# GpSimd's bias adds of a retention tile wait for the scores of the tile's third and fourth slice

## The chip, the cores and the metric

The kernel runs on one core of one Trainium2 chip. The metric is the device time of one launch in microseconds (us); a time of a kernel is the median of its runs. Engines: TensorE (PE, its weight loads PEld), VectorE (DVE), ScalarE (ACT), GpSimd (POOL), SyncE (SP, which issues DMAs).

## The reference

The input is x, 4 sequences of 1024 tokens of 256 features, float32. Three stages add to it:

```python
x = x + 0.5 * ffn(layernorm(x))       # mixture of 15 experts, top 2 of 16, plus a shared gated branch
x = x + attn(layernorm(x))            # two layers of retention, below
x = x + 0.5 * ffn(layernorm(x))       # the same weights again

def attn(x):                          # as (4, 1024, 256), retention over the tokens of a sequence
    for i in range(2):
        p = layer_norm(x, ln1_g[i], ln1_b[i]) @ proj_w[i] + proj_b[i]
        q, k, v, xo = split(p, 4)     # 16 heads of 16
        scores = einsum('bhld,bhmd->bhlm', q, k) * D        # D: causal decay per head
        ret = einsum('bhlm,bhmd->bhld', scores, v)
        ret = (ret * silu(xo)) @ reto_w[i] + reto_b[i]
        x = x + ret
        h = layer_norm(x, ln2_g[i], ln2_b[i])
        x = x + gelu(h @ ffn1_w[i] + ffn1_b[i]) @ ffn2_w[i] + ffn2_b[i]
    return layer_norm(x, lnf_g, lnf_b)
```

The stage that matters here is the middle one, and in it the two biases `reto_b` and `ffn2_b`, which are added to the residual x.

## The kernel before

The 4096 tokens are 32 columns of 128 tokens; x lies in SBUF for the whole launch (`x_sb`, in the retention code `h_sb`). A retention tile is 512 tokens, so a layer has 8 tiles and the two layers have 16, numbered 0 to 15 through both. A sequence is two tiles, so an odd tile goes on from the state that the even one left. A tile has four slices of 128 tokens (c = 0 to 3).

The program of each engine is written out by hand as a list of steps, one per tile, and the engines are tied by semaphores that count up. In step a, TensorE works on the retention of tile a slice by slice: it turns the slice's keys (`turn_keys`, line 2516, which waits until VectorE has updated the state for the slice before), makes the scores of the next slice (`scores`, 2505, four quads of a bank each, each quad counted in `scores_done`), puts in part of the first feed-forward product of tile b = a-1 (`feed_in`, lines 83 to 85), and multiplies masked scores with values and state (`retain`, 2530 and 2537) and keys with values (`outer`, 2548). After the four slices come the second feed-forward product of tile b, the output projection of tile a, and the projections of tile a+1.

VectorE masks the scores: `masked(a, c)` is four instructions of 128x512 (line 2221) that read the scores in PSUM and the mask `past` in SBUF; the first of them waits for the first quad, `scores_done` at NQ * (SUB * a.n + c) + 1, where NQ = SUB = 4. In the loop over the slices, round c masks slice c+1. Then `update_state` (2241 for the first slice of an even tile; 2243 and twice 2246 for all others but the last slice of an odd tile) makes the new state, and `gate_result` (2233) the gated result. Line 2246 reads the old state and `fresh`, both in SBUF. Then VectorE makes the low halves of the activations of tile b (`low_feed`, 2252), and later in the step normalises tiles to come (2154).

GpSimd has per step, in this order: `add_bias(a, 0)` (adds `reto_b` to tile a in place, 128x1024, line 2067, after a 128x1 instruction, line 2071), in steps 7, 8 and 9 one or two pieces of the next layer's weights to split (2041), the low half of the gated result (2059), of the input of tile a+1 (2051), in layer 1 the final norm of tile a-2, the widened queries of tile a+1 (2046), the low half of the feed-forward input of tile a (2055), and `add_bias(a, 1)` (adds `ffn2_b`). `add_bias(a, 0)` waits until VectorE has read tile a for its norm (`xn_done`), which happens two steps earlier; `add_bias(a, 1)` waits for the second norm of tile a (`xn2_done`), on which the instruction before it rests as well. In step 15 an add of the same shape to `near_old` (2096) follows `add_bias(15, 0)`.

Who needs the biases: `add_retention(a)` (2266) waits for `based`, that is `add_bias(a, 0)`; `add_feed(b)` (2275) in the step after waits for `fed`, that is `add_bias(b, 1)`; both come after the four slices of a step. SyncE waits for `based` and `fed` of tile 7 before it loads the second layer's biases.

At the opening, beside the first steps, the first stage's last pieces run on all engines (lines 402 to 427 and 1468 to 1545).

Of the kernel before, what the change touches and what calls it, by code (L numbers as in the profile page):

```python
# [30 lines left out]
SUB = TILE // P  # L31
# [14 lines left out]
NQ = P // QUAD  # L46
# [53 lines left out]
def run(program):  # L100
    for _ in program:
        pass
# [1629 lines left out]
def whole(n):  # L1732
    return Tile(n, n % NT, n // NT, n // 2, n % 2)


def after(a, by):

    if isinstance(a.n, int):
        return whole(a.n + by)
    return Tile(a.n + by, a.at + by, a.layer, None, None)  # L1740


def retention(nc, h_sb, ident, eps, ins, x_dram, home, first_moe, next_moe, held, x_stored):

    tag = "l"
    with ExitStack() as ctx:
# [5 lines left out]
        def sem(name):  # L1752
            sems.append(nc.alloc_semaphore(f"{tag}_{name}"))
            return sems[-1]
# [29 lines left out]
        with ExitStack() as shared:  # L1784
# [18 lines left out]
        based, fed, bias_in = sem("based"), sem("fed"), [sem(f"bias_in{i}") for i in range(2)]  # L1803
        xn0_done, xn_done, xn2_done = sem("xn0_done"), sem("xn_done"), sem("xn2_done")
# [5 lines left out]
        scores_done, probs_done, kturn_done, ks_done = (  # L1810
            sem("scores_done"), sem("probs_done"), sem("kturn_done"), sem("ks_done"))
# [51 lines left out]
        def finishes(b):  # L1863

            return b is not None and not (isinstance(b.n, int) and b.n <= NT) and b.layer == NL - 1

        def is_number(a, n):

            return isinstance(a.n, int) and a.n == n
# [19 lines left out]
        with nc.Block() as block:  # L1889

            @block.sync
            def _(sp):
                def load(kind):
                    for n in kind:
                        w, _, _, src = pieces[n]
                        sp.dma_start(w, src).then_inc(weight_in[n], 16)

                view = x_dram.rearrange("(t s p) d -> t p s d", s=SUB, p=P)
                first_moe.sync(sp)
                sp.dma_start(x_old[:, :, :], view[0]).then_inc(x_old_in, 16)  # L1900
                sp.wait_ge(x_stored, 16 * X_STORES)
                sp.wait_ge(proj_done, BLOCKS * NT)
                load(PROJ)
                sp.wait_ge(based, NT)
                sp.dma_start(bias[:, 0, :], broadcast(ins["reto_b"][1])).then_inc(bias_in[0], 16)
                sp.wait_ge(reto_done, NT)
                load(RETO)
                sp.wait_ge(fed, NT)
                sp.dma_start(bias[:, 1, :], broadcast(ins["ffn2_b"][1])).then_inc(bias_in[1], 16)
                sp.wait_ge(ffn1_done, KF * NT)  # L1910
                load(FFN1)
                sp.wait_ge(ffn2_done, NT)
                load(FFN2)
                moe = next_moe.sync(sp)
                next(moe)
                for t in range(1, NT - 2):
                    sp.wait_ge(final_done, t)
                    sp.dma_start(x_old[:, :, :], view[t]).then_inc(x_old_in, 16)
                sp.wait_ge(v_done, 2 * (final.n + 1))
                sp.wait_ge(k_done, KD * (final.n + 1))  # L1920
                sp.dma_start(near_old[:, :, :], view[NT - 2]).then_inc(near_old_in, 16)
                next(moe)
                next(moe)
                sp.wait_ge(bT_done, final.n + 1)
                sp.dma_start(last_old[:, :, :], view[NT - 1]).then_inc(last_old_in, 16)
                run(moe)
# [109 lines left out]
            @block.gpsimd  # L2036
            def _(pool):
                def split_piece(n):
                    pool.wait_ge(w_hi_done, WEIGHT_PIECES + n + 1)
                    w, hi, lo, _ = pieces[n]  # L2040
                    pool.tensor_tensor(lo, w, hi.bitcast(F32), ALU.subtract).then_inc(w_lo_done, 1)

                def widen_queries(a):
                    for g in range(KD):
                        pool.wait_ge(q_done, KD * a.n + g + 1)
                        pool.tensor_tensor(q_wide[:, g, :, :], q[:, g, :].unsqueeze(1).broadcast_to([P, PH, TILE]),  # L2046
                                           pair_mask[:, :].unsqueeze(2).broadcast_to([P, PH, TILE]), ALU.mult).then_inc(wide_q_done, 1)

                def low_a(t):
                    pool.wait_ge(a_hi_done, t.n + 1)  # L2050
                    pool.tensor_tensor(a_lo[:, :, :], full[:, :, :], a_hi[:, :, :].bitcast(F32), ALU.subtract).then_inc(a_lo_done, 1)

                def low_b(t):
                    pool.wait_ge(b_hi_done, t.n + 1)
                    pool.tensor_tensor(b_lo[:, :, :], full[:, :, :], b_hi[:, :, :].bitcast(F32), ALU.subtract).then_inc(b_lo_done, 1)

                def low_gated(t):
                    pool.wait_ge(g_hi_done, t.n + 1)
                    pool.tensor_tensor(g_lo[:, :, :], gated[:, :, :], g_hi[:, :, :].bitcast(F32), ALU.subtract).then_inc(g_lo_done, 1)  # L2059

                def add_bias(t, row, read, done):
                    tile = h_sb[:, bass.ds(t.at * SUB, SUB), :]
                    pool.wait_ge(read, t.n + 1)
                    if is_number(t, NT):
                        pool.wait_ge(bias_in[row], 16)
                    carry(4 + row)
                    pool.tensor_tensor(tile, tile, bias[:, row:row + 1, :].broadcast_to([P, SUB, D]), ALU.add).then_inc(done, 1)  # L2067

                def carry(k):

                    pool.tensor_tensor(pool_carrier[:, k:k + 1], norm1[:, 0, 0, 0:1], norm1[:, 0, 1, 0:1], ALU.mult)

                def finish(b):

                    tile = h_sb[:, bass.ds(b.at * SUB, SUB), :]
                    pool.wait_ge(xf_done, b.at + 1)
                    carry(0)
                    pool.tensor_tensor(tile, tile, normf[:, 0:1, :].broadcast_to([P, SUB, D]), ALU.mult).then_inc(scaled, 1)
                    pool.wait_ge(scaled, b.at + 1)
                    carry(1)  # L2080
                    pool.tensor_tensor(tile, tile, normf[:, 1:2, :].broadcast_to([P, SUB, D]), ALU.add).then_inc(shifted, 1)
                    pool.wait_ge(shifted, b.at + 1)
                    carry(2)
                    pool.wait_ge(x_old_in, 16 * (b.at + 1))
                    carry(3)
                    pool.tensor_tensor(tile, tile, x_old[:, :, :], ALU.add).then_inc(final_done, 1)

                def step(a):
                    b, more = around(a)
                    if a is None:  # L2090
                        run(moe)
                        return
                    add_bias(a, 0, xn_done, based)
                    if more == 0:
                        pool.wait_ge(near_old_in, 16)
                        pool.tensor_tensor(near_old[:, :, :], near_old[:, :, :], normf[:, 1:2, :].broadcast_to([P, SUB, D]),
                                           ALU.add).then_inc(near_old_done, 1)
                        next(moe)
                    for n, kind in ((NT - 1, PROJ), (NT, RETO), (NT + 1, FFN2)):
                        if is_number(a, n):  # L2100
                            for piece in kind:
                                split_piece(piece)
                    low_gated(a)
                    if more:
                        low_a(after(a, 1))
                    if finishes(b):
                        finish(after(b, -1))
                    if more:
                        widen_queries(after(a, 1))
                    if is_number(a, NT):  # L2110
                        for piece in FFN1:
                            split_piece(piece)
                    if more:
                        low_b(a)
                    add_bias(a, 1, xn2_done, fed)

                moe = next_moe.gpsimd(pool)
                next(moe)
                opening = first_moe.gpsimd(pool)
                next(opening)  # L2120
                widen_queries(whole(0))
                run(opening)
                pool.memset(v_wide[:, :, :, :, :], 0.0).then_inc(wide_zero, 1)
                steps(pool, step)

            @block.vector
# [649 lines left out]
```

## Time and profile before

| | |
|---|---|
| median of 3 runs | 1406.06 us (1405.97 to 1408.61) |
| the profiled execution, first to last instruction | 1579.5 us |
| its mean granted TensorE clock | 0.932 |
| busy in it: PE, DVE, ACT, POOL | 1351.4, 1011.0, 614.6, 571.9 us |
| retention (about 340 to 1240 us): PE, DVE, ACT, POOL busy of 900 us | 869.29, 702.09, 347.68, 339.20 us |
| bias adds (line 2067) | 32, 2.376 to 2.486 us each |

The profile is of one execution, which was longer than the timed runs. Times in it are counted from its first instruction. A row of the timeline is an instruction, or several alike one after the other (xN), with its start, its length, and in square brackets how long the engine had been idle before it and what ended that.

### The profile page before, as it was taken

What the parts mean: (1) busy time and instruction counts of PE and PEld (TensorE: products, weight loads), DVE (VectorE), ACT (ScalarE), POOL (GpSimd) and SP (SyncE); (2) the same over time, 40 slices, a digit from 0 to 9 for tenths busy, and PEclk for the clock granted to TensorE, in tenths of its full rate; (3) what the DMA queues carried; (4) which work ended last, traced back from release to release, by engine and by line L of the source; (5) the groups of instructions that cost most, each with busy time, mean ns of one, the idle gap of its engine ahead of it and who ended that gap; (6) DMA issues with size and microseconds to landing.
All of it is one profiled execution on the core that took longest, in us unless ns stands there. A gap on an engine that the chain in (4) does not pass through costs nothing.

```text
span 1579.5 us, 30698 instructions
## 1 busy us (share of the span) xinstructions
PE 1351.4 (86%) x11824; PEld 1104.9 (70%) x11824; DVE 1011.0 (64%) x2391; ACT 614.6 (39%) x1034; POOL 571.9 (36%) x460
## 2 busy tenths in 40 slices
PE   6871968876999999999998999999999676496885
PEld 3461968644788888888886888888887446496753
DVE  5661536658977877777768778797787453253623
ACT  5630635422333433343344334424455262263410
POOL 0726033352342323224424443364343704304252
PEclk9975979989999999999999999999999788698998
DMA  9963559650000000000010000000002463355542
GB/s 326 372 213 122 174 175 321 206 190 23 28 2 2 1 2 1 1 2 32 8 58 1 1 15 2 15 15 14 2 28 89 167 229 131 124 181 171 156 150 90
DMA packets 113867, 151.63 MB, mean 96 GB/s; under 512 B 12224, under 2 KB 96192, under 8 KB 113728
## 3 DMA queue, kind: packets, MB, share of 16 engines
q1 hardware_dynamic: 99328, 114.02, 21.8%
q0 software_dynamic: 12288, 33.57, 6.6%
q8 instruction: 99, 1.62, 0.4%
q10 hardware_dynamic: 2112, 2.10, 0.4%
q14 instruction: 40, 0.33, 0.1%
HBM read 78.21 MB, written 71.43 MB: 95 GB/s over the span
## 4 chain that ended last, share of the span: by engine, by line
PE 53%; DVE 16%; another core or an unknown queue 8%; issue 2%; ACT 2%; POOL 0%; DVEq 0%; ACTq 0%
PE l_w_ps L83 8%; PE l_w_ps L85 7%; PE l_w_ps L84 7%; DVE l_probs L2221 4%; PE l_banks L2505 3%; PE l_rm_ps L2537 2%; PE l_banks L83 2%; PE l_banks L84 2%; PE l_banks L85 2%; DVE l_f_lo L2252 2%; PE l_rm_ps L2530 2%; DVE l_full L2174 1%; PE b_gu_ps L83 1%; PE b_t_ps L1284 1%
## 5 line engine op out<-in xcount | busy, mean ns | idle before, releaser
L2221 DVE TENSOR_TENSOR l_probs<-l_banks,l_past 128x512 f32<-128x512 f32 x256 | 160.1, 684 | 29.8 <-PE l_banks L2505 29.7
L1964 ACT ACTIVATE l_act_f<-l_w_ps,l_ffn_b 128x512 f32<-128x512 f32 x120 | 82.7, 690 | 169.0 <-PE l_w_ps L85 163.9
L83 PE MATMUL l_w_ps<-l_w_hi,l_f_hi 128*128 128x256 f32 x496 | 143.6, 290 | 2.6 <-DVE l_f_lo L2252 2.4
L84 PE MATMUL l_w_ps<-l_w_lo,l_f_hi 128*128 128x256 f32 x496 | 139.6, 281 | 0.0
L85 PE MATMUL l_w_ps<-l_w_hi,l_f_lo 128*128 128x256 f32 x496 | 139.5, 281 | 0.0
L2059 POOL TENSOR_TENSOR l_g_lo<-l_q,l_g_hi 128x1024 fp32r<-128x1024 f32 x16 | 39.1, 2447 | 266.9 <-ACT l_g_hi L1955 266.9
L813 POOL DMA_INDIRECT b_picked<-rows,b_pos_i x64 | 61.1, 955 | 137.4 <-DMA rows<-b_yb 88.5
L83 PE MATMUL l_w_ps<-l_b_hi,l_w_hi 128*128 128x512 f32 x240 | 102.2, 426 | 0.3 <-ACT l_f_hi L1965 0.3
L83 PEld LDWEIGHTS l_w_ps<-l_w_hi,l_f_hi 128*128 128x128 f32 x496 | 93.3, 188 | 8.8 <-issue 8.7
L2252 DVE TENSOR_TENSOR l_f_lo<-l_act_f,l_f_hi 128x512 fp32r<-128x512 f32 x128 | 85.9, 703 | 18.5 <-ACT l_f_hi L1965 18.4
L2046 POOL TENSOR_TENSOR l_q_wide<-l_q,l_pair_mask 128x1024 f32<-128x1024 f32 x32 | 60.1, 1899 | 103.7 <-DVE l_q L2189 100.0
L804 POOL DMA_INDIRECT rows<-a_xn,a_pos_i x64 | 66.3, 1036 | 83.9 <-DVE a_pos_i L969 64.9
L85 PE MATMUL l_w_ps<-l_b_hi,l_w_lo 128*128 128x512 f32 x240 | 94.7, 394 | 0.0
L84 PE MATMUL l_w_ps<-l_b_lo,l_w_hi 128*128 128x512 f32 x240 | 94.5, 394 | 0.0
L84 PEld LDWEIGHTS l_w_ps<-l_w_lo,l_f_hi 128*128 128x128 f32 x496 | 93.5, 188 | 0.0
L85 PEld LDWEIGHTS l_w_ps<-l_w_hi,l_f_lo 128*128 128x128 f32 x496 | 93.4, 188 | 0.0
L1965 ACT ACTIVATE l_f_hi<-l_w_ps,l_ffn_b 128x512 fp32r<-128x512 f32 x120 | 81.8, 681 | 0.0
L1943 ACT ACTIVATE l_std<-l_mv,eps 128x4 f32<-128x4 f32 x47 | 13.6, 298 | 174.4 <-DVE l_mv L2144 170.7
L2537 PE MATMUL l_rm_ps<-l_probs,l_v_wide 128*32 128x128 f32 x2048 | 78.9, 275 | 2.8 <-DVE l_v_wide L2210 2.8
L2067 POOL TENSOR_TENSOR x_sb<-x_sb,l_bias 128x1024 f32<-128x1024 f32 x32 | 77.2, 2414 | 0.0
L2505 PE MATMUL l_banks<-l_q_wide,l_kT 32*128 32x256 f32 x1024 | 74.2, 401 | 1.0 <-POOL l_q_wide L2046 1.0
L2154 DVE TENSOR_SCALAR l_xn<-x_sb,l_mv,l_rstd 128x256 f32<-128x256 f32 x128 | 69.8, 606 | 1.2
(432 smaller groups left out, 4053.0 us busy)
## 6 DMA issues: line engine op xcount, KB each, us to landing
rows<-a_zeros SPq DMA_DIRECT2D x14, 1024.0 KB, 10.7
a_xb<-rows SPq DMA_DIRECT2D x46, 256.0 KB
rows<-a_yb SPq DMA_DIRECT2D x46, 256.0 KB
b_xb<-rows SPq DMA_DIRECT2D x46, 256.0 KB
rows<-b_yb SPq DMA_DIRECT2D x46, 256.0 KB
a_w_in<-in_moe_w SPq DMA_DIRECT2D x15, 384.0 KB, 10.2
low_dram<-a_w_lo SPq DMA_DIRECT2D x15, 384.0 KB
b_w_lo<-low_dram SPq DMA_DIRECT2D x15, 384.0 KB
```

Source lines behind the costliest of these rows:

```text
L83: tensor.matmul(out, w_hi, x_hi, start=start, stop=False)
L84: tensor.matmul(out, w_hi, x_lo, start=False, stop=False)
L85: return tensor.matmul(out, w_lo, x_hi, start=False, stop=stop)
L804: pool.indirect_dma_start(own_rows[b], bass.IndirectOffsetOnAxis(ap=pos_i[:, b, k, c:c + 1], axis=0), normal(START[b] + c), None).then_inc ...
L1964: nc.scalar.activation(act_f[:, f, :], hidden_ps(b, f), ACT.Gelu, bias=ffn1_b[:, b.layer, f:f + 1]).then_inc(act_done, 1)
L1965: nc.scalar.activation(f_hi[:, f, :], hidden_ps(b, f), ACT.Gelu, bias=ffn1_b[:, b.layer, f:f + 1]).then_inc(f_hi_done, 1)
L2067: pool.tensor_tensor(tile, tile, bias[:, row:row + 1, :].broadcast_to([P, SUB, D]), ALU.add).then_inc(done, 1)
L2154: last = dve.tensor_scalar(dst(s), tile_of(t, s), mv[:, s, 0:1], rstd[:, s:s + 1], ALU.subtract, ALU.mult)
L2221: dve.tensor_tensor(probs[c % 2][:, r * w:(r + 1) * w].rearrange("p (h n) -> p h n", n=P), banks[:, r, :].rearrange("p (h n) -> p h n", n= ...
L2252: dve.tensor_tensor(f_lo[:, f, :], act_f[:, f, :], f_hi[:, f, :].bitcast(F32), ALU.subtract).then_inc(f_lo_done, 1)
L2505: last = pe.matmul(banks[:, r, g * PH * P:(g + 1) * PH * P], kT[rows, g, t], q_wide[rows, g, :, t], start=True, stop=True)
L2537: last = pe.matmul(ret_ps[r * QUAD:(r + 1) * QUAD, g * P:(g + 1) * P], v_wide[:, c, g * NQ + r, i:i + PH, :].rearrange("p i x -> p (i x)") ...
```

## The change

`add_bias` gets one more argument, `tile_now`. Where that is given, GpSimd waits, besides for the read, for the scores of a slice of `tile_now`: of the fourth slice (index 3) for `add_bias(a, 0)`, whose `tile_now` is tile a itself, and of the third (index 2) for `add_bias(a, 1)`, whose `tile_now` is the next tile a+1. The count is that of the slice's first quad, the same for which VectorE's first mask of that slice waits. `add_bias(15, 1)` has no tile after it and is left as it was.

```diff
-                def add_bias(t, row, read, done):
+                def add_bias(t, row, read, done, tile_now):
                     tile = h_sb[:, bass.ds(t.at * SUB, SUB), :]
                     pool.wait_ge(read, t.n + 1)
+                    if tile_now is not None:
+                        pool.wait_ge(scores_done, NQ * (SUB * tile_now.n + 3 - row) + 1)
                     if is_number(t, NT):
                         pool.wait_ge(bias_in[row], 16)
                     carry(4 + row)
...
-                    add_bias(a, 0, xn_done, based)
+                    add_bias(a, 0, xn_done, based, a)
...
-                    add_bias(a, 1, xn2_done, fed)
+                    add_bias(a, 1, xn2_done, fed, after(a, 1) if more else None)
```

No instruction changes its place in an engine's list; only waits are added. GpSimd's list before, from the end of step 0 into step 1 (low half of the feed-forward input, both bias adds each behind its 128x1 instruction, low half of the gated result). Semaphores are shared between stages and carry the name of the first that used them: a_picked_in5 is here `xn2_done`, a_picked_in4 is `xn_done`.

```order
L2055 TENSOR_TENSOR l_b_lo<-l_full,l_b_hi 128x1024 [waits l_b_hi_done]
L2071 TENSOR_TENSOR l_pool_carrier<-l_norm 128x1 [waits a_picked_in5]
L2067 TENSOR_TENSOR x_sb<-x_sb,l_bias 128x1024
L2071 TENSOR_TENSOR l_pool_carrier<-l_norm 128x1 [waits a_picked_in4]
L2067 TENSOR_TENSOR x_sb<-x_sb,l_bias 128x1024
L2059 TENSOR_TENSOR l_g_lo<-l_q,l_g_hi 128x1024 [waits l_g_hi_done]
```

The same place of GpSimd's list in the changed kernel, where the lines of `add_bias` are two further down:

```order
L2055 TENSOR_TENSOR l_b_lo<-l_full,l_b_hi 128x1024 [waits l_b_hi_done]
L2073 TENSOR_TENSOR l_pool_carrier<-l_norm 128x1 [waits l_scores_done,a_picked_in5]
L2069 TENSOR_TENSOR x_sb<-x_sb,l_bias 128x1024
L2073 TENSOR_TENSOR l_pool_carrier<-l_norm 128x1 [waits l_scores_done,a_picked_in4]
L2069 TENSOR_TENSOR x_sb<-x_sb,l_bias 128x1024
L2059 TENSOR_TENSOR l_g_lo<-l_q,l_g_hi 128x1024 [waits l_g_hi_done]
```

The order is the same; both 128x1 instructions, and so the adds behind them, now wait for `scores_done` too.

## Rows read from the trace of the kernel before

**Rows 1.** Windows: PE, PEld, DVE, ACT, POOL busy us (instructions), granted clock, DMA share, GB/s
```profile
1240.00:1580.00 340.00, 240.84 (x1399) 187.33 (x1398) 136.80 (x309) 121.26 (x243) 111.95 (x117) 0.85 0.47 150
400.00:1170.00 770.00, 756.08 (x8024) 637.30 (x8022) 595.43 (x1382) 291.58 (x425) 291.03 (x176) 1.00 0.04 12
```
**Rows 2.** Waits from 340 to 1240 us: total us, times, longest
```profile
PE l_rm_ps L2516 <- DVE l_state L2246: 8.2, 9, 2.7
```
**Rows 3.** Timeline of VectorE in step 7 (an odd tile)
```profile
735.88 0.99 DVE L2246 SCALAR_TENSOR_TENSOR l_state<-l_state,l_state_decay,l_fresh 128x128 f32<-128x128 f32 x2
...
738.52 2.48 DVE L2221 TENSOR_TENSOR l_probs<-l_banks,l_past 128x512 f32<-128x512 f32 x4 [0.70 <-PE l_banks L2505]
...
741.37 0.61 DVE L2246 SCALAR_TENSOR_TENSOR l_state<-l_state,l_state_decay,l_fresh 128x128 f32<-128x128 f32 x2
...
744.68 2.48 DVE L2221 TENSOR_TENSOR l_probs<-l_banks,l_past 128x512 f32<-128x512 f32 x4 [0.70 <-PE l_banks L2505]
...
754.54 1.82 DVE L2252 TENSOR_TENSOR l_f_lo<-l_act_f,l_f_hi 128x512 fp32r<-128x512 f32 x1 [1.41 <-ACT l_f_hi L1965]
```
**Rows 4.** Timeline of GpSimd in step 7
```profile
734.05 2.41 POOL L2067 TENSOR_TENSOR x_sb<-x_sb,l_bias 128x1024 f32<-128x1024 f32 x1
...
736.61 2.48 POOL L2067 TENSOR_TENSOR x_sb<-x_sb,l_bias 128x1024 f32<-128x1024 f32 x1
745.63 2.40 POOL L2041 TENSOR_TENSOR l_wp_lo<-l_wp,l_wp_hi 128x1024 fp32r<-128x1024 f32 x1 [6.54 <-ACT l_wp_hi L1938]
```
**Rows 5.** Timeline of TensorE in step 7
```profile
735.85 0.40 PE L85 MATMUL l_w_ps<-l_b_hi,l_w_lo 128*128 128x512 f32 x1
736.92 0.44 PE L2516 MATMUL l_rm_ps<-ident,l_kT 128*128 128x128 f32 x2 [0.67 <-DVE l_state L2246]
...
743.14 0.38 PE L2516 MATMUL l_rm_ps<-ident,l_kT 128*128 128x128 f32 x2
```
**Rows 6.** Timeline, VectorE's first state update in steps 1, 9 and 15
```profile
418.60 0.93 DVE L2246 SCALAR_TENSOR_TENSOR l_state<-l_state,l_state_decay,l_fresh 128x128 f32<-128x128 f32 x2
...
846.62 1.90 DVE L2246 SCALAR_TENSOR_TENSOR l_state<-l_state,l_state_decay,l_fresh 128x128 f32<-128x128 f32 x2
...
1165.83 0.96 DVE L2246 SCALAR_TENSOR_TENSOR l_state<-l_state,l_state_decay,l_fresh 128x128 f32<-128x128 f32 x2
```
**Rows 7.** Timeline, GpSimd's second bias add in step 9
```profile
845.71 2.40 POOL L2067 TENSOR_TENSOR x_sb<-x_sb,l_bias 128x1024 f32<-128x1024 f32 x1
```
**Rows 8.** Line 2221, all: ns min/median/max, first and last start
```profile
L2221 DVE TENSOR_TENSOR l_probs<-l_banks,l_past x256: 673/682/694, 355.3 to 1176.4; 128x512 f32<-128x512 f32 x128
```
**Rows 9.** Timeline of VectorE at the opening (step 0)
```profile
357.95 4.30 DVE L2154 TENSOR_SCALAR x_sb<-x_sb,l_mv,l_rstd 128x256 f32<-128x256 f32 x4
```
**Rows 10.** Line 2154, VectorE, 357 to 363 us: ns min/median/max
```profile
L2154 DVE TENSOR_SCALAR x_sb<-x_sb,l_mv,l_rstd x4: 400/760/2617, 358.0 to 361.9; 128x256 f32<-128x256 f32 x4
```
**Rows 11.** Timeline of GpSimd at the opening
```profile
357.53 1.40 POOL L2123 MEMSET l_v_wide<- 128x1536 f32 x1
...
359.08 2.38 POOL L2067 TENSOR_TENSOR x_sb<-x_sb,l_bias 128x1024 f32<-128x1024 f32 x1
```
**Rows 12.** Timeline of TensorE in step 0
```profile
367.18 1.08 PE L2548 MATMUL l_rm_ps<-l_v_wide,l_ks 128*32 128x128 f32 x16 [0.50 <-DVE l_ks L2227]
...
380.13 1.15 PE L2505 MATMUL l_banks<-l_q_wide,l_kT 32*128 32x256 f32 x16
```
**Rows 13.** Timeline of VectorE in step 0, around its masks of slice 3
```profile
380.87 1.22 DVE L1545 TENSOR_TENSOR l_w_lo<-l_w,l_w_hi 128x1024 fp32r<-128x1024 f32 x1
...
385.18 0.61 DVE L2246 SCALAR_TENSOR_TENSOR l_state<-l_state,l_state_decay,l_fresh 128x128 f32<-128x128 f32 x2
```
**Rows 14.** Timeline of VectorE late in step 15
```profile
1185.82 0.69 DVE L2252 TENSOR_TENSOR l_f_lo<-l_act_f,l_f_hi 128x512 fp32r<-128x512 f32 x1 [2.44 <-ACT l_f_hi L1965]
```
**Rows 15.** Timeline of GpSimd, an instruction released by TensorE
```profile
348.88 1.89 POOL L2046 TENSOR_TENSOR l_q_wide<-l_q,l_pair_mask 128x1024 f32<-128x1024 f32 x1 [3.70 <-PE a_acc_ps L427]
```
**Rows 16.** Timeline of TensorE, the instruction that released it
```profile
346.90 1.89 PE L427 MATMUL a_acc_ps<-a_w_sh,a_sh_late 128*128 128x256 f32 x8
```

## The prediction

> **What bounds the kernel now.** I read the windows first. In the steady part of the retention stage (400 to 1170 us) TensorE is busy 756 of 770 us at full granted clock, VectorE 595, GpSimd 291 [rows 1]. So GpSimd has time to spare, and a change of when it works can only pay through somebody else's wait. The table of waits then says where TensorE does wait: nine times, 8.2 us in all, its key turn (line 2516) waits for VectorE's state update, line 2246 [rows 2]. The timeline of an odd step, step 7, shows one of the nine. Line 2246, a pair, takes 0.99 us after the first masks and 0.61 us after the next [rows 3]. During the long one GpSimd's first bias add runs from 734.05 to 736.46 and the second from 736.61 [rows 4]; TensorE's last feed-forward matmul is done at 736.25, and it stands idle 0.67 us until the state is there [rows 5]. So the bias adds hold up a VectorE instruction on the chain that sets the end.
>
> **The eight odd steps.** In the first slice of every odd tile the pair of line 2246 falls into the bias adds: 0.93 us in step 1, 0.96 in step 15, 1.90 in step 9, and 0.97 to 0.99 in the other five, of which step 7's 0.99 is the row shown [rows 3, 6]. In step 9 the cause is plainest: the add runs from 845.71 to 848.11, the pair starts at 846.62 inside it and ends at 848.52 [rows 6, 7]. Undisturbed the pair takes 0.61 [rows 3]. The excess is 0.32 in step 1, 1.29 in step 9, 0.35 in step 15, and 0.36, 0.36, 0.38, 0.37 and 0.36 in the others: 3.79 us. Even tiles lose nothing there, since their first update is line 2241, which reads PSUM.
>
> Moved, both adds start where a mask starts. GpSimd needs 0.15 us for the small instruction ahead (736.46 to 736.61) and 2.41 for the add [rows 4], so it is done 2.56 us after the start of the masks; line 2246 comes 2.85 us after it (738.52 to 741.37) [rows 3]. The masks read PSUM, and all 256 took between 673 and 694 ns [rows 8], those beside a bias add too, as in step 7 just ahead of 735.88: I price the masks at 0 and the state update behind them at 0, with 0.29 us to spare. If that room were missing, TensorE covers it in the steady steps: the state update in slice 2 of step 7 ends at 741.98 and the key turn starts, held by nothing but TensorE's own work, at 743.14, 1.16 us later [rows 3, 5]. In slice 3 the cover is longer still.
>
> Is the gain then taken by the next wait? In step 7, without the excess, the state is there 0.38 us earlier, at 736.49, still 0.24 after TensorE's last matmul [rows 5]; so TensorE starts earlier by all of it, and what follows (scores, masks, feed-forward matmuls) hangs on TensorE alone. I take all 3.79; the bound below is 0.
>
> **The opening.** In step 0 line 2154, four instructions, takes 4.30 us [rows 9]; one of the four takes 2617 ns where the shortest takes 400 [rows 10]. It covers the bias add at 359.08 to 361.46 [rows 11]. The memset of `v_wide` ahead of it, until 358.93, stays and goes on costing the first of the four its time. Without the add: 2.617 - 0.400 = 2.22 us less. VectorE then runs without a pause to the key copy that releases TensorE at 367.18 [rows 12], so I take all 2.22.
>
> **What else is moved.** The waits stand in GpSimd's queue ahead of the low half of the gated result, which needs all four slices anyway. `based` and `fed` are needed only after the four slices. In steps 7 and 9 the first weight split is now behind the bias add: in step 7 the add starts with the masks at 744.68 [rows 3], ends at 747.24, and the split starts 1.61 us later than at 745.63 [rows 4]. It then holds up the third slice's state update by as much, but VectorE idles 1.41 us a little later [rows 3]; 0.20 us a step is left at most, 0.4 in all, and since nobody on TensorE needs that state before the fourth slice I take 0. In step 15 the add to `near_old`, of the shape of a bias add and priced so at 2.41 us, moves behind the masks of slice 3 and holds up VectorE by that much; its idle 2.44 us at 1185.82 [rows 14] swallows it. SyncE's bias loads for the second layer go out some microseconds later, a step ahead of their use.
>
> By the Trainium skill (SBUF — State Buffer, Who interferes with whom) a VectorE instruction with two SBUF inputs and a GpSimd instruction that reads SBUF exclude each other, and the one that starts first holds the other up for its whole length. In step 9 the trace agrees (1.90 us beside 2.40). The rule speaks against the change where it moves work beside such instructions: applied to the 31 state updates behind the masks, it would cost nothing as long as the add is done first, and up to 2.41 us each otherwise.
>
> **The sum.** -3.79 - 2.22 = -6.01 us: 1579.5 would become 1573.5 in the profiled execution. That one is 173 us longer than the median; after 1240 us its granted clock is 0.85 on average, while the retention stage, where all terms lie, runs at 1.00 [rows 1]. I therefore carry the difference over as it stands: 1406.06 - 6.01 = 1400.05, say 1400.1 us (-0.43%). Its own range is 1398.5 to 1402.
>
> **Rivals.**
> A. The opening's gain is given back in step 0. There the fourth slice's scores run from 380.13 to 381.28 [rows 12], so GpSimd is released between about 380.85 (five eighths of them) and 381.3. VectorE's line 1545, SBUF to SBUF, starts at 380.87 [rows 13]. If it is first, GpSimd waits until 382.09 and is done by 384.65, before the state update at 385.18. If the add is first, line 1545 waits about 2.41 us, on a stretch where VectorE sets the pace: -3.79 - 2.22 + 2.41 = -3.60, so 1402.5 us. By the Trainium skill's rule on who starts first, either may come. Against it: the small instruction puts the add at 381.0 at the earliest, just behind line 1545's start.
>
> B. Nothing is gained: the collisions belong to the profiled execution, or another wait takes their place at once. 1406.1 us. For: the profile is 12% longer than the runs. Against: all waits of rows 2 end with that line, at full clock.
>
> C. More: without the profiler the adds stand so that all eight odd steps lose what step 9 loses. 8 x 1.29 + 2.22 = 12.5: 1393.5 us. Only one row of eight speaks for it.
>
> D. Slower. GpSimd is released by TensorE much later than VectorE is, and the add beside the masks of slice 2 runs on into the state update, in 15 steps. Costs begin when it is late by more than 0.29 + 1.16 = 1.45 us, cancel the gain at 1.45 + 6.0/15 = 1.85, and at 2.3 us make 15 x 0.85 - 6.0 = +6.8: 1412.8 us. Against it: a GpSimd instruction released by TensorE started at 348.88, 0.09 us after the matmuls' end at 348.79 [rows 15, 16].
>
> That the change doesn't do what it says can hardly be: the adds would have to find the scores already there, but the add at 734.05 stands 4.5 us ahead of the masks it is to run beside.
>
> **How the numbers follow.** Forecast 60%, A 14%, B 12%, C 7%, D 7%. The predicted time is the forecast's. The range, 1397.0 to 1404.5, holds the forecast, A and some of the edges of B and C. A measurement of this kernel tells a change from none at about 0.2%, 2.8 us. Forecast, A and C lie beyond that on the fast side: 81% faster; B is within: 12%; D is slower: 7%.
>
> **What would show it.** Right: line 2246 at 0.61 us in the first slice of all odd steps, TensorE's waits for it down from 8.2 to about 4.4 us (it idles less, by 3.8), line 2154 at the opening near 2.1 us, each bias add ended before the next line 2246. Wrong: line 2246 long in slices 2 or 3 with TensorE idle behind it (D); line 1545 near 3.6 us in step 0 (A); the steps shortened but the time not (B).

## The result, and the profile after

The changed kernel takes 1399.93 us (median of 6 runs, 1399.54 to 1401.41), the kernel before 1405.73 us on the same chip (6 runs, 1402.80 to 1408.61): ratio 0.996, 95% interval 0.9947 to 0.9973. That is 5.8 us less; the forecast was 6.01 less and 1400.1 us, so faster, and inside both ranges.

The profiled execution of the changed kernel is one like the timed runs: 1398.0 us from first to last instruction, granted clock 0.983 on average. That of before was 1579.5 us long, so the spans of the two say nothing together. What can be compared is a stretch: from the start of the first widened queries (line 2046) to the start of the last low half of a gated result (line 2059). In the changed kernel the rows that bound it are these (GpSimd's timeline).

```profile
283.69 3.74 POOL L2046 TENSOR_TENSOR l_q_wide<-l_q,l_pair_mask 128x1024 f32<-128x1024 f32 x2 [0.67 <-PE a_acc_ps L427]
...
1119.08 2.37 POOL L2059 TENSOR_TENSOR l_g_lo<-l_q,l_g_hi 128x1024 fp32r<-128x1024 f32 x1 [0.82 <-ACT l_g_hi L1955]
```

Before, it starts at 348.88 [rows 15] and ends with this row:

```profile
1191.03 2.37 POOL L2059 TENSOR_TENSOR l_g_lo<-l_q,l_g_hi 128x1024 fp32r<-128x1024 f32 x1 [0.82 <-ACT l_g_hi L1955]
```

So the stretch is 842.15 us before and 835.39 after, 6.76 less. From the start to step 1's first state update (418.60 before [rows 6], 350.38 after) it is 69.72 and 66.69: 3.03 less at the opening. The other 3.73 us come in steps 1 to 15.

The windows of the changed kernel (columns as in [rows 1]; the steady part lies 65 us earlier) show TensorE at full granted clock in the steady part; over the whole launch each engine runs as many instructions as before. The last window is at 0.99 where that of before was at 0.85. What made the execution of before long lies outside the stretch: 65 us ahead of it (348.88 against 283.69) and 110 us behind it (1579.5 - 1191.03 against 1398.0 - 1119.08). No run here shows why.

```profile
335.00:1105.00 770.00, 759.79 (x8107) 640.05 (x8106) 597.66 (x1385) 297.53 (x437) 289.88 (x175) 1.00 0.04 11
1175.00:1398.00 223.00, 208.81 (x1369) 171.48 (x1367) 129.61 (x272) 115.16 (x232) 108.30 (x111) 0.99 0.67 214
```

What TensorE waits for, from 275 to 1175 us (total, times, longest). The state update, `l_state` (line 2248 now), stood at 8.2 us in nine waits [rows 2]; the other two read the same before. Of the 4.2 us that are left, 2.69 are one wait in step 0, which is as long in both kernels.

```profile
PE l_rm_ps L83 <- POOL l_g_lo L2059: 4.6, 2, 3.5
PE l_rm_ps L2518 <- DVE l_state L2248: 4.2, 7, 2.7
PE l_rm_ps L2451 <- DVE l_xn L2156: 4.0, 2, 3.6
```

Step 7 again, VectorE, the answer to [rows 3]. The first state update is now as long as the second, 0.61 us; the third has become 2.50.

```profile
666.60 0.61 DVE L2248 SCALAR_TENSOR_TENSOR l_state<-l_state,l_state_decay,l_fresh 128x128 f32<-128x128 f32 x2
668.87 2.48 DVE L2223 TENSOR_TENSOR l_probs<-l_banks,l_past 128x512 f32<-128x512 f32 x4 [0.70 <-PE l_banks L2507]
671.72 0.61 DVE L2248 SCALAR_TENSOR_TENSOR l_state<-l_state,l_state_decay,l_fresh 128x128 f32<-128x128 f32 x2
...
675.02 2.48 DVE L2223 TENSOR_TENSOR l_probs<-l_banks,l_past 128x512 f32<-128x512 f32 x4 [0.70 <-PE l_banks L2507]
677.88 2.50 DVE L2248 SCALAR_TENSOR_TENSOR l_state<-l_state,l_state_decay,l_fresh 128x128 f32<-128x128 f32 x2
...
684.88 1.81 DVE L2254 TENSOR_TENSOR l_f_lo<-l_act_f,l_f_hi 128x512 fp32r<-128x512 f32 x1 [1.16 <-ACT l_f_hi L1965]
```

GpSimd in the same step, the answer to [rows 4]. Each add starts with its masks and is over before the state update: 669.05 + 2.39 = 671.44, and the update comes at 671.72. All 31 moved adds end 0.26 us or more ahead of the next update. The weight split follows the second add at once and is what holds the third update.

```profile
668.91 0.20 POOL L2073 TENSOR_TENSOR l_pool_carrier<-l_norm 128x1 f32<-128x1 f32 x1 [4.24 <-PE l_banks L2507]
669.05 2.39 POOL L2069 TENSOR_TENSOR x_sb<-x_sb,l_bias 128x1024 f32<-128x1024 f32 x1
675.07 0.20 POOL L2073 TENSOR_TENSOR l_pool_carrier<-l_norm 128x1 f32<-128x1 f32 x1 [3.62 <-PE l_banks L2507]
675.21 2.40 POOL L2069 TENSOR_TENSOR x_sb<-x_sb,l_bias 128x1024 f32<-128x1024 f32 x1
677.56 2.41 POOL L2041 TENSOR_TENSOR l_wp_lo<-l_wp,l_wp_hi 128x1024 fp32r<-128x1024 f32 x1
```

TensorE in the same step: the key turn now waits 0.29 us, 0.38 less than the 0.67 of [rows 5].

```profile
667.27 0.44 PE L2518 MATMUL l_rm_ps<-ident,l_kT 128*128 128x128 f32 x2 [0.29 <-DVE l_state L2248]
```

The opening, VectorE: the norm takes 2.07 us, not 4.30 [rows 9]. In step 0 line 1545 keeps its 1.22 [rows 13], and the state update after it its 0.61.

```profile
292.77 2.07 DVE L2156 TENSOR_SCALAR x_sb<-x_sb,l_mv,l_rstd 128x256 f32<-128x256 f32 x4
...
311.77 1.22 DVE L1545 TENSOR_TENSOR l_w_lo<-l_w,l_w_hi 128x1024 fp32r<-128x1024 f32 x1
...
316.08 0.61 DVE L2248 SCALAR_TENSOR_TENSOR l_state<-l_state,l_state_decay,l_fresh 128x128 f32<-128x128 f32 x2
```

GpSimd in step 0: its small instruction is released while line 1545 runs, takes 0.74 us instead of 0.20, and the add behind it is done at 315.36, before the update at 316.08.

```profile
312.30 0.74 POOL L2073 TENSOR_TENSOR l_pool_carrier<-l_norm 128x1 f32<-128x1 f32 x1 [18.58 <-PE l_banks L2507]
313.00 2.36 POOL L2069 TENSOR_TENSOR x_sb<-x_sb,l_bias 128x1024 f32<-128x1024 f32 x1
```

### The profile page after: what moved, and what is told of

Same layout as the page of the kernel before. It is cut to its first block, busy times and chain, and to the rows that moved or that the text cites. A ratio compares the mean times of both kernels' runs of the same rounds, so it can differ in the third digit from the quotient of the medians.

```text
span 1398.0 us, 30727 instructions
## 1 busy us (share of the span) xinstructions
PE 1316.6 (94%) x11824; PEld 1086.2 (78%) x11824; DVE 1009.6 (72%) x2391; ACT 615.2 (44%) x1034; POOL 575.0 (41%) x460
## 4 chain that ended last, share of the span: by engine, by line
PE 63%; DVE 15%; issue 1%; ACT 1%; SPq 1%; DMA 0%; POOL 0%; DVEq 0%; ACTq 0%
PE l_w_ps L83 9%; PE l_w_ps L85 8%; PE l_w_ps L84 8%; DVE l_probs L2223 5%; PE l_banks L2507 4%; PE l_rm_ps L2539 3%; PE l_banks L83 2%; PE l_banks L84 2%; PE l_banks L85 2%; PE l_rm_ps L2532 2%; PE b_gu_ps L83 2%; PE b_gu_ps L84 2%; PE b_gu_ps L85 2%; DVE l_f_lo L2254 2%; PE b_t_ps L415 1%; DVE l_full L2176 1%
## 5 line engine op out<-in xcount | busy, mean ns | idle before, releaser
L2073 POOL TENSOR_TENSOR l_pool_carrier<-l_norm 128x1 f32<-128x1 f32 x56 | 11.1, 204 | 148.3 <-PE l_banks L2507 124.2
```

## The experiments

Theory T: a GpSimd add and a VectorE instruction that works from SBUF to SBUF shut each other out (the last section says for which of these the traces show it); the gain is the eight odd updates (3.8 us) and the opening's norm (2.2 us), with some 0.8 us of TensorE's clock at the opening. Theory R: each add that stands at the start of a step costs it some 0.19 us, wherever it goes instead. Ratios are to the kernel before on the same chip (1405.55 us in the first four experiments, 1407.41 in the others); "stretch" is the one above, 842.15 us before. Its part from step 1's first state update to its end is 772.43 us before and 768.70 in the changed kernel (768.79 in a second profile); below it is called steps 1 to 15.

**Only the opening's add waits.**

```diff
-                    add_bias(a, 0, xn_done, based, a)
+                    add_bias(a, 0, xn_done, based, a if is_number(a, 0) else None)
...
-                    add_bias(a, 1, xn2_done, fed, after(a, 1) if more else None)
+                    add_bias(a, 1, xn2_done, fed, None)
```

> Only the bias add of tile 0 waits (for the scores of its fourth slice); the 31 others stand as before the change. Theory T (a GpSimd add and a VectorE instruction between SBUF operands shut each other out, and all the gain is eight state updates at the start of the odd steps, 3.8 us, plus the opening, 2.2 us of line 2154 and some 0.8 us of TensorE clock): 3.0 us faster than before (ratio 0.998), line 2154 at the opening 2.1 us, the odd steps' first state update still 0.93 to 1.9 us. Rival R (GpSimd's adds cost a little wherever they stand at the start of a step, 6 us over 32 adds, 0.19 us each): 0.2 us faster, ratio 1.000.

Measured: 1403.51 us, 0.9985 (0.9972 to 0.9998); stretch 839.70, 2.45 less; steps 1 to 15 772.74, as before. The norm at the opening is short and the odd steps stay long, as in these rows of VectorE's timeline (the norm, and the first updates of steps 7 and 9):

```profile
292.21 2.37 DVE L2156 TENSOR_SCALAR x_sb<-x_sb,l_mv,l_rstd 128x256 f32<-128x256 f32 x4
...
667.58 0.99 DVE L2248 SCALAR_TENSOR_TENSOR l_state<-l_state,l_state_decay,l_fresh 128x128 f32<-128x128 f32 x2
...
778.38 2.33 DVE L2248 SCALAR_TENSOR_TENSOR l_state<-l_state,l_state_decay,l_fresh 128x128 f32<-128x128 f32 x2
```

The opening is worth about 2 us by itself (0.3 to 3.9 by the interval), less than the 3.0 of theory T.

**All adds wait but the opening's.**

```diff
-                    add_bias(a, 0, xn_done, based, a)
+                    add_bias(a, 0, xn_done, based, None if is_number(a, 0) else a)
```

> As after the change, but the bias add of tile 0 doesn't wait. Theory T: 3.8 us faster than before (ratio 0.997), line 2154 at the opening again 4.3 us, the state updates of the odd steps 0.61 us. Rival R: 5.8 us faster, ratio 0.996.

Measured: 1401.43 us, 0.9976 (0.9960 to 0.9992); stretch 837.19, 4.96 less. The interval leaves room for both theories; steps 1 to 15 do not: 768.55, 3.88 less, where T has 3.8 and R 5.8. All odd first updates are at 0.61, and the norm at the opening is long again:

```profile
291.85 4.57 DVE L2156 TENSOR_SCALAR x_sb<-x_sb,l_mv,l_rstd 128x256 f32<-128x256 f32 x4
```

The two parts add up: -2.0 and -4.1 us are -6.1, against -5.8 for both at once. One thing was not expected: this kernel, with the long norm, is still 1.1 us ahead of before at the first key copy of step 1 (65.40 us after the stretch's start; before 66.49). So about a microsecond that the profile of before lost at its opening was not the add's doing; the section on the hardware comes back to it.

**The first bias is added at once, the second waits** (`ffn2_b` waits as in the changed kernel, for the scores of the third slice; `reto_b` has no wait of its own for scores and follows it, so both adds stand back to back behind that wait).

```diff
-                    add_bias(a, 0, xn_done, based, a)
+                    add_bias(a, 0, xn_done, based, None)
```

> Only the second bias of a tile waits (for the scores of the next tile's third slice); the first bias follows it at once, since it waits for the read alone. Theory T: the first add then runs from about 2.6 to 5.1 us after the start of the masks and shuts out the state update at 2.85, which ends some 2.3 us late in 15 steps; TensorE covers 1.16 us of that, so 15 x 1.1 = 17 us are lost against a gain of 3.8: 13 us slower than before (ratio 1.009). The opening is as before. This is the slower rival of the prediction, made on purpose. Rival R: half of the gain, 3 us faster, ratio 0.998.

Measured: 1421.31 us, 1.0108 (1.0088 to 1.0129), 15.8 us slower; stretch 856.75. The adds are as far from the start of the step as in the changed kernel, so by R this should have been faster: R falls. The timeline of step 7 shows rival D at work. GpSimd:

```profile
681.71 2.39 POOL L2069 TENSOR_TENSOR x_sb<-x_sb,l_bias 128x1024 f32<-128x1024 f32 x1
...
684.20 2.40 POOL L2069 TENSOR_TENSOR x_sb<-x_sb,l_bias 128x1024 f32<-128x1024 f32 x1
```

VectorE's second state update of the step, and TensorE's key turn behind it:

```profile
684.37 2.64 DVE L2248 SCALAR_TENSOR_TENSOR l_state<-l_state,l_state_decay,l_fresh 128x128 f32<-128x128 f32 x2
...
687.07 0.44 PE L2518 MATMUL l_rm_ps<-ident,l_kT 128*128 128x128 f32 x2 [0.76 <-DVE l_state L2248]
```

The second add starts 0.17 us ahead of the update and holds it until 687.01. From one key turn to the next TensorE now needs 687.07 - 679.92 = 7.15 us instead of 673.48 - 667.27 = 6.21 in the changed kernel: 0.94 us lost of the update's 2.03, so TensorE covers 1.09 (the prediction read 1.16). Fourteen steps show a wait of 0.75 to 0.94 us there, and step 15, where the add to `near_old` follows as well, one of 2.87 behind an update of 4.73. The time between these two key turns grows by 0.91 to 1.11 us in the fourteen steps and by 3.02 in step 15, 16.3 us together; with the 2.2 us that the opening doesn't gain, this is most of the 21.4 us between this stretch and the changed kernel's.

**The second bias is added at once, the first waits.**

```diff
-                    add_bias(a, 1, xn2_done, fed, after(a, 1) if more else None)
+                    add_bias(a, 1, xn2_done, fed, None)
```

> Only the first bias of a tile waits (for the scores of its own fourth slice); the second is added as before, right behind the low half of the feed-forward input. Theory T: the second bias alone holds up the odd steps' first state update just as long as both did (it ends at the same time, and the update goes in before the next add), so 0.93 to 1.9 us stay there; what is left is the opening: 3.0 us faster (ratio 0.998), the same as with the opening alone. Rival R: half of the steady gain and a little, 3.2 us faster; here only the rows tell the two apart: by R the state updates would be shorter.

Measured: 1401.19 us, 0.9972 (0.9956 to 0.9988); stretch 837.46, 4.69 less; steps 1 to 15 770.99, 1.44 less. Seven odd steps keep their long update (0.93 to 0.99), but step 9's is short, where T expected it to stay long: that sub-forecast missed. In step 9 two adds stand ahead of the update, and [rows 7] show the later one; in GpSimd's list that is the *first* bias of tile 9, whose wait alone moves it off. VectorE's first updates in steps 7 and 9:

```profile
667.08 0.98 DVE L2248 SCALAR_TENSOR_TENSOR l_state<-l_state,l_state_decay,l_fresh 128x128 f32<-128x128 f32 x2
...
777.73 0.61 DVE L2248 SCALAR_TENSOR_TENSOR l_state<-l_state,l_state_decay,l_fresh 128x128 f32<-128x128 f32 x2
```

The 1.29 us of step 9 thus belong to the first bias of tile 9. The 2.5 us of the other seven steps belong to the second bias of the tile before, which still holds the update there when the first bias has moved away.

**The kernel before, with adds of one column.** Nothing waits longer than before; both adds work on one element of each partition, so that nearly all of the two biases is left out.

```diff
-                    pool.tensor_tensor(tile, tile, bias[:, row:row + 1, :].broadcast_to([P, SUB, D]), ALU.add).then_inc(done, 1)
+                    pool.tensor_tensor(tile[:, 0:1, 0:1], tile[:, 0:1, 0:1], bias[:, row:row + 1, 0:1], ALU.add).then_inc(done, 1)
```

> The kernel before the change, with each bias add cut to one column (1x1 of 128 partitions), so that nearly all of both biases is left out and the adds cost GpSimd next to nothing. Theory T: the adds after the change cost nothing on the path, so leaving them out brings the same as moving them: 6 to 7 us faster than before (ratio 0.9955), state updates 0.61 us, line 2154 at the opening 2.1 us. A rival by which the moved adds still cost something beside the masks: clearly faster than the changed kernel, ratio under 0.994.

Measured: 1399.02 us, 0.9947 (0.9927 to 0.9967); stretch 835.50. Without the adds' time the kernel is where the changed kernel is: that one's stretch is 835.39, and 835.93 in a second profile; steps 1 to 15 are 768.79 here, 768.70 and 768.79 there. The interval of the ratio reaches below the rival's 0.994, so the time alone doesn't exclude it; the stretches do. In them the moved adds cost nothing on the path: the change has recovered all that the adds' length had cost.

**The changed kernel, two weight splits earlier.** In step 8 the same exclusion remains: the second norm of tile 8, which its feed-forward product waits for, takes 6.38 us beside two weight splits (6.40 before). This kernel does the splits ahead of the widened queries.

```diff
-                    if more:
-                        widen_queries(after(a, 1))
                     if is_number(a, NT):
                         for piece in FFN1:
                             split_piece(piece)
                     if more:
+                        widen_queries(after(a, 1))
+                    if more:
                         low_b(a)
```

> As after the change, and in step 8 GpSimd splits the two pieces of the first feed-forward weight before it widens the queries, not after. After the change those splits (4.75 us) hold up VectorE's second norm in step 8, line 2156, to 6.38 us instead of 2.3, and TensorE waits 3.56 us for it. Theory T: the norm is back at 2.3 us; the splits now run beside the norm of the tile to come, which ends some 2 to 3 us later with more room behind it; the time is 2 to 3.5 us below the changed kernel, 8 to 10 below before (ratio 0.994). Rival: the later norm delays the residual adds by as much, and nothing is gained over the change (ratio 0.996).

Measured: 1395.02 us (1393.50 to 1397.85), 0.9924 (0.9899 to 0.9948); the changed kernel on the same chip 1399.87 (1397.29 to 1401.23). That is 4.85 us less, more than expected; it beats both kernels. Steps 1 to 15 are 764.08 us, 4.6 to 4.7 less. The changed kernel's timeline in step 8, VectorE, GpSimd and TensorE together:

```profile
760.80 6.38 DVE L2156 TENSOR_SCALAR l_xn<-x_sb,l_mv,l_rstd 128x256 f32<-128x256 f32 x4
...
761.96 4.75 POOL L2041 TENSOR_TENSOR l_w_lo<-l_w,l_w_hi 128x1024 fp32r<-128x1024 f32 x2
...
767.24 1.87 PE L2451 MATMUL l_rm_ps<-ident,l_xn 128*128 128x128 f32 x8 [3.56 <-DVE l_xn L2156]
```

The same with the splits early:

```profile
750.35 4.77 POOL L2041 TENSOR_TENSOR l_w_lo<-l_w,l_w_hi 128x1024 fp32r<-128x1024 f32 x2
...
751.68 4.25 DVE L2156 TENSOR_SCALAR l_xn<-x_sb,l_mv,l_rstd 128x256 f32<-128x256 f32 x4
...
762.77 2.85 DVE L2156 TENSOR_SCALAR l_xn<-x_sb,l_mv,l_rstd 128x256 f32<-128x256 f32 x4
...
765.68 1.09 PE L2451 MATMUL l_rm_ps<-ident,l_xn 128*128 128x128 f32 x8 [0.41 <-DVE l_xn L2156]
```

TensorE's wait shrinks by 3.15 us, from 3.56 to 0.41. The eight transposes behind it take 1.09 us instead of 1.87, since the granted clock is 1.00 there and was 0.56 after the long wait (767 to 770 us in the changed kernel); that is 0.78 more, 3.93 us together, and the next matmuls were slowed too (granted 0.70 from 769 to 772). The expectation had left this out. The splits now run into the norm ahead, that of a tile to come (4.25 us), where TensorE has other matmuls: it is busy 8.00 of 8 us from 757 to 765. The second norm of tile 8 comes down to 2.85 us, not to the 2.3 that was expected.

**The changed kernel again.**

> The changed kernel again, beside the others on the same chip: ratio 0.996 to before (0.9947 to 0.9973 was measured).

Measured: 1399.87 us, 0.9955 (0.9938 to 0.9972); stretch 835.93. It agrees with the first measurement.

## Why the prediction was right, point by point

- The eight odd steps, -3.79: right. All eight first updates are at 0.61 or 0.62 us, TensorE's wait for them went from 8.2 to 4.2 us (forecast 4.4), and steps 1 to 15 are 3.73 us shorter. From the key turn ahead of the update to the one behind it seven odd steps are 0.32 to 0.37 us shorter and step 9 is 1.29 shorter: 3.74 together, all of the 3.73. So the gain arrived at TensorE and nothing took it back. The run with adds of one column shows that the length of the adds is the cause.
- The opening, -2.22: right for the norm, which lost 2.23 us; "all taken" holds in some executions only. Counted from the stretch's start, the key copy that releases TensorE comes at 17.83 us before, and at 17.82 in the two experiments with a full add at once in the opening. It comes at 15.59 in the changed kernel and at 15.62 in two experiments: all of the gain. In the changed kernel's second profile and in two experiments it comes at 16.32 or 16.33, so 0.7 us are lost. There VectorE waits on its way for a product of TensorE, which was granted 0.51 (second profile, 291.7 to 297):

```profile
297.08 0.69 DVE L2212 TENSOR_TENSOR l_v_wide<-l_w_ps,l_v_b 128x512 f32<-128x512 f32 x1 [0.62 <-PE l_w_ps L85]
```

At the first key copy of step 1, the two experiments with a full add at once in the opening stand at 65.40 and 65.65 us, the five others and the changed kernel at 63.24 to 63.92: 1.5 to 2.4 us arrive there. The profile of after is 3.03 us ahead at step 1's first update, but about 1 us of this is a difference of clock between the two profiled executions.
- Masks beside adds, priced 0: right. All 256 masks take 677 to 694 ns (line 2223), 673 to 694 before [rows 8]; 93 of them lie wholly beside a bias add.

```profile
L2223 DVE TENSOR_TENSOR l_probs<-l_banks,l_past x256: 677/683/694, 290.2 to 1104.5; 128x512 f32<-128x512 f32 x128
```

- State updates behind the masks, priced 0 with 0.29 us to spare: right, and the room is 671.72 - 671.44 = 0.28 us. The cover behind it, read as 1.16 us, is 1.09 by the third experiment, which shows what the change would have cost 2.5 us later.
- Moved splits and the add to `near_old`, priced 0: right in sum. The third updates of steps 7, 9 and 15 take 2.50 us and no wait of TensorE follows; before `low_feed` in step 7 VectorE still idles 1.16 us [rows 3: 1.41]. One such collision was not foreseen, a smaller split in step 8 that holds a state update to 1.37 us; nobody waits for it either.
- The rivals: A did not come. Line 1545 started at 311.77, the small instruction was released at 312.30 and was held by it, so VectorE kept its order, as the prediction's point against A said. It wasn't close: GpSimd was released 0.53 us after line 1545's start, and 0.53 or 0.54 us in the four other runs with this wait. B is out by all comparisons with before. C is out: the timed gain is 5.8 us, not 12.5. D's place and price were real, as the third experiment shows, but GpSimd is released 0.04 us after VectorE's masks (668.91 and 668.87), not 1.45 us.
- Carrying the difference over from an execution of 1579.5 us: right in its result, 5.8 us timed against 6.01. The reason given holds for the odd steps, not for the opening. The rows for the clock begin at 400 us [rows 1]; behind the norm of the opening TensorE was granted 0.50 and 0.85 in the profile of before (364 to 375 us), which fits the microsecond by which the stretch shows more than the timed runs.

The Trainium skill (SBUF — State Buffer, Who interferes with whom) lets whichever of the two instructions starts first hold the other up for its whole length. The runs agree both ways round: an update that started 0.17 us behind an add took 2.64 us (the add 2.40), and GpSimd's small instruction beside VectorE's line 1545, which had started first, 0.74 us instead of 0.20.

## What to carry to other kernels

When slack work runs SBUF to SBUF on GpSimd, ask which VectorE instructions stand beside it. Here the masks, which read PSUM, were free company; the state updates and the norms, which work between SBUF operands, were held up until the GpSimd instruction was over. Start the slack work with the former, and measure the room to the next of the latter: here 0.28 us of room and 1.09 us of TensorE's cover separate a gain of 6 us from a loss of 16. Look for the same pattern elsewhere before stopping; in step 8 it was worth another 5 us.

## What the runs showed of the hardware

- Not every VectorE instruction between SBUF operands is held. BATCH_NORM_STATS2, which reads 128x256 of `x_sb` and writes to SBUF, takes 402 to 444 ns in all 188 executions of line 2141 in the changed kernel, 80 of them wholly beside a GpSimd instruction between SBUF operands. The norm that follows it was held (6.38 us), and so were the state updates.

```profile
L2141 DVE BATCH_NORM_STATS2 l_stats<-x_sb x188: 402/412/444, 245.6 to 1155.3; 128x6 f32<-128x256 f32 x188
```

- An instruction that waits gets its turn between two of the other engine: with two adds back to back, a pair of updates that came during the first was done after 0.93 to 0.99 us [rows 3, 6]; in step 7 it was over at 736.87, when the second add had run 0.26 of its 2.48 us [rows 4].
- TensorE's granted clock fell to or towards the lower of its two levels (0.50, 1.2 GHz) after some of its idle times, not after others of the same length. Ahead of the same matmuls of the opening it idled 2.23 us before and 2.22 in the changed kernel; it was then granted 1.00 (357.5 to 361) and 0.58 (292.4 to 296.5). Before, it idled 2.75 us ahead of 364.75 and was granted 0.50 from 364 to 369 and 0.85 from 369 to 375; twelve matmuls of line 415 took 6.67 us. In the changed kernel and in all seven other runs, with or without the add in the opening, they take 5.42 us, at 1.00 in the changed kernel, but there 2.69 us of idle ahead of 316.75 are followed by 0.72 from 316 to 322, while in the kernel before the same wait left the clock at 1.00 (385 to 390). TensorE's timeline before, and then in the changed kernel:

```profile
364.75 1.93 PE L2537 MATMUL l_rm_ps<-l_probs,l_v_wide 128*32 128x128 f32 x32 [2.75 <-DVE l_v_wide L2210]
...
368.19 6.67 PE L415 MATMUL a_acc_ps<-a_xT_late,a_w_in_last 128*128 128x512 f32 x12
```

```profile
300.34 5.42 PE L415 MATMUL a_acc_ps<-a_xT_late,a_w_in_last 128*128 128x512 f32 x12
...
316.75 0.65 PE L2518 MATMUL l_rm_ps<-ident,l_kT 128*128 128x128 f32 x2 [2.69 <-DVE l_state L2248]
```

So about a microsecond differs from one execution to the next at the opening, and no run here decides what sets it.
